# A graph network kernel: 1616 record columns for 1632, the second copy of x kept on the chip, fills of 16 records, and the first stage's stores and counts reordered

## The diff under test

The record array has 1616 columns (202 groups) for 1632 (204): the padding to a multiple of four groups goes. It is filled in 101 parts of 16 columns, 52 of them from the sync queue (26 ahead of the rows and group loads, 26 behind), 49 from ScalarE's queue; before there were 68 parts of 24. The stores of h, one for each of 49 steps, become one store in the second stage. In the first stage TensorE does three product steps ahead of the counts that they were tied to, so that the last product step comes before the last count, and ScalarE's last pass over the low digits comes behind its last step. The fields are loaded in parts of 56, 54, 50 and 42 groups. x2 stays in on-chip memory, so its store to HBM and its load ahead of the last product go. In the last gather group only the two pairs of columns that hold records are worked on.

```diff
...
 EG = -(-USED // (2 * G)) * 2
-NGS = -(-EG // 4) * 4
+NGS = EG
...
 REC = F_AGAIN + FW
-FILL = 24
+FILL = 16
+QUARTERS = (56, 54, 50, 42)
...
 BIG, FAR = 3.0e38, -1.0e30
-assert TILES % (2 * FILL) == 0 and NG == 4 * NB and R_END <= P and NGS % 4 == 0 and TAIL_U > 0 and 0 < REST <= GE
+assert TILES % FILL == 0 and NG == 4 * NB and R_END <= P and sum(QUARTERS) == NGS and TAIL_U > 0 and 0 < REST <= GE and 0 < TAIL_U < 4
...
     h_d = dram("h_d", (NODES_P, D), F32)
-    x2_d = dram("x2_d", (NODES_P, D), F32)
...
                     sp.wait_ge(s_pad, 6)
-                    for k in range(EARLY):
+                    for k in range(EARLY // 2):
...
-                    def store(it):
-                        sp.wait_ge(s_ev, it + 1)
-                        sp.dma_start(h_d.rearrange("(b p) d -> b p d", p=P)[bass.ds(it, 1), :, :].rearrange("o p d -> (o p) d"),
-                                     xs[:, bass.ds(it, 1), :].rearrange("p o d -> p (o d)")).then_inc(s_hs, 16)
...
                     load_group(sp, 1, 1)
-                    with sp.Fori(0, NB) as it:
-                        store(it)
+                    for k in range(EARLY // 2, EARLY):
+                        fill(sp, k)
...
-                    def step(it, par, last=False):
+                    def step(it, par, round_of=None):
...
                         pe.transpose(tp[:, 0:P], hb[:, :], ident[:, :]).then_inc(s_t, 1)
-                        if not last:
-                            count(it + 2, par)
+                        if round_of is not None:
+                            count(round_of, par)
...
                     pe.wait_ge(s_wx, 1)
-                    pairs(pe, step, NB - 3)
-                    step(NB - 3, 0)
+                    step(0, 0)
+                    step(1, 1)
+                    step(2, 0)
+                    step(3, 0, 2)
+                    with pe.Fori(2, NB // 2) as i:
+                        step(i * 2, 1, i * 2 - 1)
+                        step(i * 2 + 1, 0, i * 2)
+                    step(NB - 1, 1, NB - 2)
+                    count(NB - 1, 0)
...
                     prefixes_counted(pe, 0)
-                    step(NB - 2, 1, last=True)
-                    step(NB - 1, 0, last=True)
...
                     step(0)
-                    with act.Fori(1, NB - 5) as it:
+                    with act.Fori(1, NB - 4) as it:
...
                     for s in range(2):
-                        step(NB - 5 + s)
+                        step(NB - 4 + s)
...
                     act.wait_ge(s_far, 1)
-                    step(NB - 3)
                     step(NB - 2)
+                    step(NB - 1, last=True)
                     near_of(act, 0, 0)
-                    step(NB - 1, last=True)
...
                         load(i * 2 + 1, 1)
-                    sp.wait_ge(s_hs, 16 * NB)
+                    sp.dma_start(h_d.rearrange("(b p) d -> p b d", p=P), xs[:, :, :]).then_inc(s_hs, 16)
+                    sp.wait_ge(s_hs, 16)
...
             with ExitStack() as ctx:
-                CH = 4
-                SC = S // CH
+                CH = len(QUARTERS)
+                bounds = [G * sum(QUARTERS[:k]) for k in range(CH + 1)]
...
                     for k in range(CH):
-                        sp.dma_start(fld[:, k * SC:(k + 1) * SC, :].rearrange("p (i t) f -> p i (t f)", t=2),
-                                     twos[:, k * SC // 2:(k + 1) * SC // 2, 0:2 * FW]).then_inc(s_in[k], 16)
+                        sp.dma_start(fld[:, bounds[k]:bounds[k + 1], :].rearrange("p (i t) f -> p i (t f)", t=2),
+                                     twos[:, bounds[k] // 2:bounds[k + 1] // 2, 0:2 * FW]).then_inc(s_in[k], 16)
...
                         act.wait_ge(s_in[k], 16)
-                        at = slice(k * SC, (k + 1) * SC)
+                        at = slice(bounds[k], bounds[k + 1])
...
                         act.activation(high_dst[:, at], fld[:, at, F_DHIGH], ACT.Copy)
-                        gs = slice(k * SC // G, (k + 1) * SC // G)
+                        gs = slice(bounds[k] // G, bounds[k + 1] // G)
                         by_group = fld[:, at, F_DHIGH].rearrange("p (g j) -> p g j", j=G)
-                        act.activation(high_two[:, gs, :, :], by_group[:, :, HG:G].unsqueeze(3).to_broadcast([P, SC // G, HG, 2]),
+                        act.activation(high_two[:, gs, :, :], by_group[:, :, HG:G].unsqueeze(3).to_broadcast([P, QUARTERS[k], HG, 2]),
...
                         v.wait_ge(s_in[k], 16)
-                        lo, hi = k * SC, (k + 1) * SC
+                        lo, hi = bounds[k], bounds[k + 1]
...
                         link(ins)
-                        v.tensor_tensor_scan(rest[:, at], no_head[:, at], flat_row(ones, SC), rest[:, lo - 1:lo] if k else 0.0,
+                        v.tensor_tensor_scan(rest[:, at], no_head[:, at], flat_row(ones, hi - lo), rest[:, lo - 1:lo] if k else 0.0,
                                              ALU.mult, ALU.add)
-                        link(v.tensor_tensor_scan(from_first[:, at], no_head[:, at], flat_row(nought, SC),
+                        link(v.tensor_tensor_scan(from_first[:, at], no_head[:, at], flat_row(nought, hi - lo),
...
             x2 = carve(agg_flat, 0, NB * D).rearrange("p (b d) -> p b d", d=D)
+            kept = carve(pw_flat, NB * HID + 2 * PG * P + 2 * GE + HID, NB * D).rearrange("p (b d) -> p b d", d=D)
...
             s_qs = [sem(f"rows_stored{k}") for k in range(RING // 2)]
-            s_xa, s_xs = sem("x2_ready"), sem("x2_stored")
+            s_xa = sem("x2_ready")
...
                                  ).then_inc(s_qs[i % (RING // 2)], 16)
-                    for c in range(NC):
-                        if lo <= starts[c] < hi:
-                            sp.wait_ge(s_xa, c + 1)
-                            sp.dma_start(x2_d[starts[c] * P:ENDS[c] * P, :].rearrange("(b p) d -> p b d", p=P), x2[:, chunk[c], :]
-                                         ).then_inc(s_xs, 16)
...
                                          .to_broadcast([P, n, HEADS, OC]), ALU.mult))
-                    v.tensor_tensor(x2[:, bs, :], x2[:, bs, :], hh[:, bs, :], ALU.add).then_inc(s_xa, 1)
+                    v.tensor_tensor(kept[:, bs, :], x2[:, bs, :], hh[:, bs, :], ALU.add).then_inc(s_xa, 1)
...
                 def stats(b):
-                    v.bn_stats(bn[:, b, :], x2[:, b, :]).then_inc(s_bn, 1)
+                    v.bn_stats(bn[:, b, :], kept[:, b, :]).then_inc(s_bn, 1)
...
                 def add(g, par, u):
-                    if not isinstance(g, int) or g < EG - 1 or u < TAIL_U:
-                        v.wait_ge(s_q[par][u], (g - par) * 16 + 32)
-                    else:
-                        v.wait_ge(s_hid, (g - 2) * PG + (u + 1))
+                    v.wait_ge(s_q[par][u], (g - par) * 16 + 32)
...
                 def group(g, par, last=False):
-                    for u in range(PG):
+                    for u in range(TAIL_U if last else PG):
...
                     onehot(0, 0, half)
-                v.wait_ge(s_xs, 16 * NC)
...
                 group(EG - 1, 1, last=True)
-                for j, b in enumerate(node_blocks(EG * G - 5) + node_blocks(EG * G - 1, 1), 3):
-                    collect(EG - 1, j, b)
+                for j in range(2 * TAIL_U - 5, 2 * TAIL_U, 4):
+                    bs = node_blocks((EG - 1) * G + j)
+                    for k in range(j, min(j + 4, 2 * TAIL_U)):
+                        collect(EG - 1 if k >= 0 else EG - 2, k % G, bs[k - j])
...
                         act.wait_ge(s_t, b - 1)
-                    act.activation(hb[:, b % 2, :], x2[:, b, :], ACT.Relu, bias=st[:, 2, b:b + 1], scale=st[:, 1, b:b + 1]).then_inc(s_h, 1)
+                    act.activation(hb[:, b % 2, :], kept[:, b, :], ACT.Relu, bias=st[:, 2, b:b + 1], scale=st[:, 1, b:b + 1]).then_inc(s_h, 1)
...
                 def group(g, par, last=False):
-                    for u in range(PG):
+                    for u in range(TAIL_U if last else PG):
...
                 turned(0, 0)
-                act.wait_ge(s_xs, 16 * NC)
+                act.wait_ge(s_xa, NC)
...
-                def hidden(g, par, u, b):
+                def hidden(g, par, u, b, pairs_in=PG):
...
                         if not first(g):
-                            pe.wait_ge(s_pre, (g - 1) * PG + (u + 3))
+                            pe.wait_ge(s_pre, (g - 1) * PG + (u + 3 if u + 2 < pairs_in else u + 1))
                         for k in range(2):
-                            for half in range(2):
+                            for half in range(2 if u + 2 < pairs_in else 1):
...
                 def group(g, par, last=False):
-                    for u in range(PG):
+                    for u in range(TAIL_U if last else PG):
...
                             summed(g - 1, 1 - par, u + 1, begin=first(g - 1))
-                        hidden(g, par, u, four[2 * (u % 2):2 * (u % 2) + 2])
```

(21 more changed lines are left out.)

## The program it belongs to

```python
edge_index = stack([src, dst])                 # row = src, col = dst
h = relu(layernorm(x))
x = x + gat(h)                                 # 4 heads of 32 channels
h = relu(layernorm(x))
x = x + mlp(h, edge_attr_64)

def gat(h):
    h = (h @ W).reshape(N, 4, 32)
    alpha = leaky_relu(s_src[row] + s_dst[col], 0.2)     # s_* = sums of h * att over the channels
    m = maximum(segment_max(alpha, row), 0)
    ex = exp(alpha - m[row])
    denom = segment_sum(ex, row) + (E - deg)[:, None] * exp(-m)
    return segment_sum((ex / denom[row])[:, :, None] * h[col], col) + bias

def mlp(h, edge_attr):                         # hidden width 256
    msg = concatenate([h[row], h[col], edge_attr])
    return segment_sum(relu(msg @ W1 + b1) @ W2 + b2, row)
```

## Baseline

| of the kernel before | |
|---|---|
| median of three runs | 5061.69 us |
| profiled execution: its own time, and its span | 5065.95 us, 5063.0 us |
| TensorE busy | 4460.6 us (88%) |
| VectorE busy | 4083.4 us (81%) |
| ScalarE busy | 3007.8 us (59%) |
| GpSimd busy | 3047.4 us (60%) |
| scatters of records (GpSimd) | 1563, 966 ns busy each, 471.9 us of issue between them |
| gathers of Q rows (GpSimd) | 1612, 950 ns busy each |
| fills of the record array | 19 from the sync queue, 49 from ScalarE's queue, 960 KB each |
| stores of h | 49 from the sync queue, 64 KB each |
| loads of the fields | 4, 1428 KB each, 38.7 us from issue to landing |
| DMA share and GB/s in 80 to 120 us | 1.02, 416 |

### One profiled run, no edit

How to read it: one execution, slowest core, us unless ns; L and a number is a source line. 1 busy time by engine, 2 the same in 40 slices (tenths; PEclk the granted TensorE clock), 3 DMA queues, 4 the chain that set the end, 5 groups by cost and what they waited for, 6 DMA issues and landing times. The chain is left out here.

```text
span 5063.0 us, 121193 instructions
## 1 busy us (share of the span) xinstructions
PE 4460.6 (88%) x35220; PEld 3803.0 (75%) x35221; DVE 4083.4 (81%) x8618; ACT 3007.8 (59%) x4292; POOL 3047.4 (60%) x3190
## 2 busy tenths in 40 slices
PE   6788888888888888820799989999999999999999
PEld 5688888888888888820788847777777777777777
DVE  9788888888888888848999967777777777777776
ACT  4366666666666666623999965555555555555554
POOL 0177777777777777740000037777777777777774
PEclk9999999999999999965899999999999999999999
DMA  9855545455544444492200046666666656656665
GB/s 399 298 137 138 138 135 137 138 137 134 136 133 137 133 133 136 134 93 15 64 0 0 0 139 157 157 159 155 159 159 156 159 155 159 159 155 159 156 158 139
DMA packets 1034447, 701.74 MB, mean 139 GB/s; under 512 B 802602, under 2 KB 841508, under 8 KB 1034412
## 3 DMA queue, kind: packets, MB, share of 16 engines
q1 hardware_dynamic: 694988, 323.53, 27.3%
q0 software_dynamic: 127392, 275.49, 17.9%
q10 hardware_dynamic: 212032, 102.30, 6.9%
HBM read 548.06 MB, written 152.93 MB: 138 GB/s over the span
## 5 line engine op out<-in xcount | busy, mean ns | idle before, releaser
L1168 POOL DMA_INDIRECT g_q<-q_d,g_aux x1612 | 1531.9, 950 | 1255.6 <-DMA q_d<-g_q 764.4
L598 POOL DMA_INDIRECT rec_d<-rec,place x1563 | 1510.4, 966 | 703.0 <-issue 471.9
L1410 ACT ACTIVATE g_hid<-g_q 128x512 f32<-128x512 f32 x808 | 506.4, 627 | 948.8 <-DVE g_q L1278 924.8
L720 PE MATMUL lk<-thirds_s,low_words 128*128 128x196 bf16 x9408 | 1064.2, 250 | 0.0
L635 DVE TENSOR_REDUCE look<-lk 128x18 f32<-128x882 f32 x784 | 841.4, 1073 | 142.0 <-PE lk L720 137.0
L1278 DVE TENSOR_TENSOR g_q<-g_hp,g_q 128x512 f32<-128x512 f32 x808 | 556.3, 688 | 482.7 <-DMA g_q<-q_d,g_aux 351.8
L1499 PE MATMUL g_hp<-pw_words 128*128 x3232 | 872.3, 392 | 0.0
L720 PEld LDWEIGHTS lk<-thirds_s,low_words 128*128 128x128 bf16 x9408 | 865.0, 109 | 1.0
L1511 PE MATMUL g_ap<-g_hid,g_oh 128*128 128x256 f32 x3232 | 839.0, 382 | 15.8 <-DVE agg L1292 13.0
L715 PE MATMUL lk<-mask,hx 122*128 122x441 bf16 x1568 | 557.6, 356 | 239.3 <-ACT low_words L219 182.8
L1292 DVE TENSOR_TENSOR agg<-agg,g_ap 128x256 f32 x1616 | 669.6, 414 | 96.7 <-DVE agg L1292 30.6
(11 more groups left out here) (256 smaller groups left out, 5767.4 us busy)
## 6 DMA issues: line engine op xcount, KB each, us to landing
low_row<-rows_d SPq DMA_DIRECT2D x392, 256.0 KB
g_ea<-rec_d SPq DMA_DIRECT2D x404, 128.0 KB, 3.0
g_lrow<-low_row_d SPq DMA_DIRECT2D x202, 256.0 KB
rec<-in_ea ACTq DMA_DIRECT2D x196, 256.0 KB
rec_d<-pad ACTq DMA_DIRECT2D x49, 960.0 KB, 12.6
hx_row<-rows_d SPq DMA_DIRECT2D x392, 98.0 KB
g_q<-q_d,g_aux POOLq DMA_INDIRECT x1612, 4.1
rec_d<-rec,place POOLq DMA_INDIRECT x1563
```

The lines of the kernel that those rows point to most:

```text
L598: pool.indirect_dma_start(rec_d, bass.IndirectOffsetOnAxis(ap=place[0:n, at, j:j + 1], axis=0), rec[0:n, at, j, :], None).then_inc(s_sc[at ...
L720: mm = pe.matmul(to[:, (1 + s * HEADS) * NB:(1 + (s + 1) * HEADS) * NB], low_two[:, par, s, slots], thirds_s[:, third, s, :], start=False, ...
L1168: pool.indirect_dma_start(qg[:, par, j, :], None, q_d, bass.IndirectOffsetOnAxis(ap=aux[:, par, j, 1:2].bitcast(I32), axis=0)).then_inc(s_ ...
```

## Timing with the edit

Run time went down by 0.6%.

The kernel after takes 5031.7 us, the median of four runs (5031.02 to 5032.81), against 5062.34 us for the kernel before in the same comparison (5060.82 to 5064.13): 30.6 us or 0.6% less. The ratio is 0.994, with a 95% interval of 0.9925 to 0.9956.

The account below looks back on a forecast made before the run. Bounds: the sync queue's h stores at the barrier, GpSimd's scatters in the second stage, TensorE in the gather stage. Gains of 18.5, 3, 4.6, 5.0 and about 0 sum to 31 us: 5031 us, 5021 to 5046 in 8 of 10 cases.

Parts of the forecast that it names:

- The main cause: End of first stage: the sync queue issues 49 stores of h until 213.68 us and so holds the barrier.
- the first term: End of first stage: an earlier barrier moves everything behind it forward, 18.5 us gained.
- the last term: Gather stage: half of the last group goes, at 10.0 us a group, 5.0 us gained.
- The step that missed at the barrier: End of first stage: with the h store moved and product steps reordered, the barrier falls at about 195.5 us.
- Carried through the second stage: Second stage: 1563 scatters, one every 1.26 us, make 1969 us, so an earlier barrier moves everything behind it.
- The softmax and the weighing: Softmax: smaller last fields part, fewer groups, less arithmetic, 3 us together; weighing: two groups fewer at 2.3 us each, 4.6 us.
- x2 kept on the chip: Loads and stores of x2 removed: they are not waited for, so about 0 gained.
- The way to a slower kernel: Fills: shorter rows move a quarter slower, land near 250 us, first scatter some 20 us late; about 5068 us, slower 0.02.

## Review

### Why the prediction was right, and where its terms were off

The prediction was 5031 us with a range of 5021 to 5046 us; measured are 5031.7 us. The main cause held and most terms held. Two misses of about 2 us each in the first term cancelled, which is luck, and the last term was 1.1 us too high.

**The main cause.** The first stage ended late because the sync queue was still issuing 49 single stores of h until 213.7 us, while VectorE had been done since 194.8 us and ScalarE since 200.4. At that moment 14 of the stores were still to be issued, the first of them just starting (from the timeline of the kernel before):

```profile
200.40 13.28 SPq L280 DMA_DIRECT2D h_d<-xs  x14
```

Taking those stores out of the first stage of the old kernel, and nothing else, moved the barrier (the start of the second stage, for which all engines and queues wait) from 214.16 to 200.90 us and the time by 13.5 us (ratio 0.9973). One store with the same bytes, still in that stage, moved the barrier to 201.39 us and the time by 9.4 us. Putting the 49 stores back into the new kernel, behind its fills, moved the barrier from 197.78 to 236.88 us and cost 40.0 us. So what held the barrier is the issuing of many stores and not their bytes; whether the bytes in the first stage cost some of the 4.1 us between 13.5 and 9.4 is open. Of the 16.4 us that the barrier moved in all, the stores make 13.3 and the new order of steps and counts 3.1. The issue times of these stores in the kernel before say the same (engine, operation, count, then min, median and max in ns, and below it from issue to landing):

```profile
L280 SPq DMA_DIRECT2D h_d<-xs x49: 338/1317/5371, 118.1 to 213.3; - x49
...
DMA to landing us min/median/max: 1.6/7.8/20.9
```

An issue that can take 0.34 us took 1.3 in the median and up to 5.4. Of the 95.5 us from the first issue to the end of the last, 69.5 are in the 49 issues; the other 26.0 are between them, where the trace has the loop's own register and branch instructions. Of the 13.28 us after ScalarE was through, only 6.3 are issues. The Trainium skill, on the page "Perfetto Trace Analysis", section "DMA Instruction — HWDGE (DVE, Sync)", says that this reported span covers waiting for the descriptor generator, generating and the sequencer's own increments, not the moving of the data. The trace agrees: the single store of h in the new kernel shows 0.38 us of issue and 15.0 us to landing.

**The step that missed at the barrier.** The forecast had the barrier at about 195.5 us, 18.5 gained, as though the reordering of product steps and counts cost VectorE nothing. It fell at 197.8: 16.4 gained. Three product steps now stand ahead of the third count, and VectorE waits for it once (from the timeline of the kernel after):

```profile
51.78 2.29 DVE L337 TENSOR_TENSOR oh_low<-low_src,iota_g 128x4096 bf16<-128x4096 bf16 x1 [2.50 <-PE cnt L414]
```

VectorE is busy without a break from 52 to 190 us in both kernels, so the 2.50 us stand at the end: its last table starts at 196.89 us instead of 194.24. The reordering pays all the same, as it takes ScalarE's tail off the end: with the old order put back into the new kernel, VectorE had its last table at 194.29 us again, but ScalarE was through only at 200.4 and the barrier fell at 200.90 us.

**What the forecast did not have.** The first scatter moved by 17.8 us, 1.4 more than the barrier. TensorE had stood 16.2 us before its first product of the second stage; now it stands 3.3. In the kernel before, the first three groups of six products ran at half the speed of the later ones (1.19 us for 0.67), in the kernel after only the first did in full. Before:

```profile
217.68 1.19 PE L720 MATMUL lk<-thirds_s,low_words 128*128 128x196 bf16 x6
219.33 1.19 PE L720 MATMUL lk<-thirds_s,low_words 128*128 128x196 bf16 x6
220.99 1.19 PE L720 MATMUL lk<-thirds_s,low_words 128*128 128x196 bf16 x6
222.61 0.67 PE L720 MATMUL lk<-thirds_s,low_words 128*128 128x196 bf16 x6
```

After:

```profile
201.30 1.19 PE L720 MATMUL lk<-thirds_s,low_words 128*128 128x196 bf16 x6
202.95 0.86 PE L720 MATMUL lk<-thirds_s,low_words 128*128 128x196 bf16 x6
204.00 0.67 PE L720 MATMUL lk<-thirds_s,low_words 128*128 128x196 bf16 x6
```

The granted clock reads 1.00 in this stretch of both kernels, so the two speeds are read from the rows. The length of the idle time before is not what decides how many groups are slow. With the old order put back into the new kernel TensorE had stood only 2.9 us, and three groups were slow all the same; with the 49 stores put back it had stood 42.4 us, and the third was nearly through at the higher speed (0.76 us). But the slow groups do account for the 1.4 us: from the barrier to the first scatter it is 15.6 and 15.5 us in the two kernels with three slow groups, 15.2 and 14.9 in the two with two and a part of the third, and 14.3 in the two with one and a part of the second. What decides how many are slow was not found.

**Carried through the second stage.** The forecast said that GpSimd's scatters, 1.26 us each, bound that stage, so that an earlier start moves all behind it. Held: from first scatter to third stage it is 1991.9 us before and 1991.4 after, and 17.8 us became 18.3. The gain survived because the stage has one bottleneck from start to end. It need not come out to the tenth: over the six kernels traced that stretch is 1990.9 to 1994.2 us, and with the store of h moved, and nothing else, 13.7 us at the first scatter were 11.5 at the third stage.

**The softmax and the weighing.** Forecast 3 and 4.6 us, measured 2.9 and 4.5. Two groups of 204 fewer give each stage its share, and the smaller last part of the fields gives 1.2 us of the 2.9. The two other kernels traced that keep the 1632 columns have 205.0 and 205.3 us of softmax, and the two others with 1616 columns 202.35 and 202.4 (before 205.3, after 202.4).

**The gather stage.** Forecast 5.0 us, half of a group of 10.0. The spans show 8.4, of which 4.1 are no effect of the change that could be shown. From the last load of indices to the last stage the three of the six kernels that have the full last group need 24.4, 24.9 and 24.9 us, the three with the short one 20.6, 20.8 and 21.3: 3.9 us for the short tail, less than half a group, because the collecting of the sums behind the last product stays. From the first load of indices in its loop to the last the stage took 1998.2 us before and 1994.2 after, but of the two kernels that change only the store of h, and have the gather stage of before, one took 1999.0 and the other 1994.2. So the body varies by some 5 us from one execution to the next, and the profiled execution of before, 3.6 us above its median, had it long. This accounts for most of the gap between 33.6 us of spans and 30.6 of medians; what varies was not found.

**x2 kept on the chip.** Forecast about 0, as these loads and stores were said not to be waited for. The 0 held: the stretch of normalising and making P and Q took 73.74 us before and 73.72 after, though six stores left it. The reason held only in part: in the last stage of the kernel before VectorE waited 3.17 us for x2. It no longer does, but that stage took 41.0 us before and 41.5 after, as TensorE, which is busy for 37.7 and 37.8 us of it, fills it.

**The way to a slower kernel** was that fills in shorter rows move a quarter slower, land near 250 us and hold the first scatter. They did not: the last of the 101 fills was issued at 191.3 us and landed 7.9 us later, and the first scatter, at 212.03 us, waited last for VectorE's record. From 120 to 160 us the DMA engines moved 421 GB/s where it had been 411.

So the sum by the traces is 18.3 (first and second stage) + 2.9 + 4.5 + 3.9, 29.6 us, less 0.5 in the last stage: 29.1 us, where the medians differ by 30.6. The other 1.5 us are less than what the gather stage varies by. The forecast of 31.1 had the first term 0.2 us too high: the wait of 2.5 us that it left out cost 2.1 at the barrier, and by luck the faster start (1.4) and a slightly shorter second stage (0.5, within what it varies by) nearly made that up. The last term was 1.1 too high.

### What to carry to other kernels

Where a barrier ends a stage, look for the engine or queue that reaches it last, also when it only issues transfers: a queue that issues one small store for each step of a loop can be behind all the engines, and one store of the same bytes cost 0.38 us of issue here. Time won ahead of a stage with a single bottleneck comes out at its end, here to within some 2 us of 2000, so it is worth reading which engine keeps its rhythm from first to last instruction. When a reordering puts work ahead of a count that another, fully busy engine depends on, the wait is paid once and stays to the end of the stage (2.5 us here); weigh it against the tail that it removes (here the barrier still came 3.1 us earlier).

### What the runs showed of the hardware that was not expected

With the 49 stores put back into the new kernel, a pass of their loop took the sync queue 2.9 us for the first 12, while fills were still moving, and 1.1 us for the other 37. The issues themselves, with count, then min, median and max in ns:

```profile
L280 SPq DMA_DIRECT2D h_d<-xs x49: 338/339/7384, 161.3 to 236.0; - x49
```

The issue is 0.34 us in 36 of the last 37 passes; the other 0.7 us of each of these passes lie between two issues, where the loop's register and branch instructions are. So with the DMA engines nearly free (a share of 0.21 from 196 to 236 us), more of a pass went to the loop than to the issue. ScalarE's queue, in the kernels before and after, issued each of its 49 fills in 0.34 to 0.38 us, from about 45 to 200 us. Long issues fell on the queue that issues back to back, not on the one that issues once in 3.0 to 3.2 us; that the pace is the reason was not tested.

One scatter issue in each kernel took 6.3 to 7.3 us where the others take 0.96, and always while VectorE ran one long addition of two operands in SBUF, the on-chip memory. In the kernel before:

```profile
2189.95 6.33 POOL L598 DMA_INDIRECT rec_d<-rec,place  x1 [0.30 <-issue]
...
2188.77 6.68 DVE L694 TENSOR_TENSOR xb<-xb,bias_b 128x6272 f32<-128x6272 f32 x1
```

The scatter ends 0.83 us behind the addition, and the same pair shows in all six traces. The Trainium skill, on the page "SBUF — State Buffer", section "Who interferes with whom", says that a VectorE instruction with two inputs in SBUF contends with a GpSimd instruction that reads SBUF. The trace is in line with that, though no run here moved the addition to test it. As the scatters bound the second stage, some 5 us may lie there, an estimate from 6.3 us less the usual 0.96, in every kernel of this study alike.
